# A Mamba layer with an expert stage on eight cores: the first stage's order of work is changed

## The diff under test

The blocks of `w_in` for xi are loaded and cast first, those for z behind them, and both token halves are loaded near the start. A list (`FIRST`) orders the 64 pieces of TensorE's first stage: xi tiles in both halves, three z pieces for each pair of xi tiles in the second half of the list, and the other 20 z pieces between the parts of the prelude. The convolution on VectorE works on 1024 tokens at a time with three `xi_pad` buffers. The spreading of the taps (`cwd`) is moved from VectorE to GpSimd, which also makes the two bias rows one after the other, and stores the cast weights in groups. z of the first segment passes through a ring in place of x's staging buffer. The wait for everything of the first stage (`after_first`) stands later on each engine. In every unit `du` is turned by eight transposes into one `psG` bank as bf16, with one evacuation of 1024 columns, in place of eight matmuls into two banks with two evacuations of 512. The casts of the tail's weights in the last segment are spread otherwise, and buffers are laid out anew in SBUF and PSUM.

```diff
-for hh in range(2):
-    TURN["tr", 0, hh] = len(TURN)
+TURN["tr", 0, 0] = len(TURN)
...
-CASTW = {LAST + (1 + k if k < 32 else 40 + 4 * (k - 32)): k for k in range(64)}
+CASTW = {LAST + (1 + k if k < 16 else 36 + 2 * (k - 16) if k < 32 else 68 + 3 * (k - 32)): k
+         for k in range(64)}
...
+def first_pieces():
+    pieces, z = [], [("z", k // 2, k % 2) for k in range(32)]
+    for q in range(8):
+        pieces += [("xi", 2 * q + k % 2, k // 2) for k in range(4)]
+        if q >= 4:
+            pieces += z[3 * q - 12:3 * q - 9]
+    return pieces + z[12:]
+FIRST = first_pieces()
+PIECE = {piece: p for p, piece in enumerate(FIRST)}
+NZ1 = 44
...
+            load_w(0)
+            load_x(1)
+            for q in range(1, NWG):
                 load_w(q)
-                if q == 5:
-                    load_x(1)
-                if q == 3:
+                if q == 2:
...
+                if q == 10:
+                    e.wait_ge(s_dtlo, 1)
+                    e.dma_start(out=wdt[65:66, :], in_=vstage[64:65, 0:DI // 2].bitcast(BF16)
+                                ).then_inc(s_lo, 16)
...
+            store_first_u(0)
+            store_first_u(4)
+            store_first_u(8)
+            for i in range(3):
+                store_first_z(i)
+            store_first_u(12)
+            e.wait_ge(s_ust, 64)
             e.wait_ge(s_wcast, NWG)
...
+            e.dma_start(out=u_sb[0][:, :], in_=u_hbm[0, 0, :, 0:SH]).then_inc(s_ul[0], 16)
...
+            def first_piece(p):
+                kind, m, c = FIRST[p]
+                e.wait_ge(s_xb, c + 1)
+                e.wait_ge(s_wcast, (8 if kind == "z" else 0) + m // 2 + 1)
+                wait(e, s_ev, p - 3)
+                for kc in range(8):
+                    mm = e.matmul(psA[p % 4][:, :], w_in_ap(kc, m + (16 if kind == "z" else 0)),
+                                  xb[:, (8 * c + kc) * CS:(8 * c + kc + 1) * CS],
+                                  start=(kc == 0), stop=(kc == 7))
+                mm.then_inc(s_in, 1)
...
-            def turn_du(g, hh):
-                out = bank(TURN["tr", g, hh])
+            def turn_du(g):
+                out = bank(TURN["tr", g, 0])[:, :].bitcast(BF16)
                 e.wait_ge(s_du, g + 1)
-                for k in range(4):
-                    mm = e.matmul(out[:, k * 128:(k + 1) * 128],
-                                  du[:, (4 * hh + k) * 128:(4 * hh + k + 1) * 128],
-                                  ident[:, :], start=True, stop=True)
+                for k in range(NTB):
+                    mm = e.transpose(out[:, k * 128:(k + 1) * 128],
+                                     du[:, k * 128:(k + 1) * 128], ident[:, :])
...
+            e.wait_ge(s_idld, 16)
+            for p in range(NZ1 + 1):
+                first_piece(p)
+                if p + 1 < NZ1 and FIRST[p + 1][:1] + FIRST[p + 1][2:] == ("xi", 0) \
+                        and FIRST[p + 1][1] % 2 == 0 and FIRST[p + 1][1] >= 4:
+                    for dc in (FIRST[p + 1][1] - 4, FIRST[p + 1][1] - 3):
+                        project_x(dc)
+            project_x(12)
+            project_x(13)
+            first_piece(NZ1 + 1)
+            project_x(14)
+            first_piece(NZ1 + 2)
+            project_x(15)
+            first_piece(NZ1 + 3)
+            e.wait_ge(s_xdbl, NPRO)
+            e.wait_ge(s_lo, 16)
             for hh in range(2):
                 raw_dt(0, hh)
+            for p in range(NZ1 + 4, NZ1 + 7):
+                first_piece(p)
             turn_bc(0)
-            for half in range(8):
-                spread_c(0, half)
-            for hh in range(2):
-                turn_du(0, hh)
+            first_piece(NZ1 + 7)
+            for k in range(4):
+                spread_c(0, 2 * k)
+                spread_c(0, 2 * k + 1)
+                first_piece(NZ1 + 8 + 2 * k)
+                first_piece(NZ1 + 9 + 2 * k)
+            turn_du(0)
+            for p in range(NZ1 + 16, len(FIRST)):
+                first_piece(p)
+            e.wait_ge(s_ev, len(FIRST))
...
+            def silu_u(dc):
+                e.wait_ge(s_conv, dc + 1)
+                if dc == 0:
+                    e.wait_ge(s_xb, 2)
+                e.activation(out=ub[:, dc * SH:(dc + 1) * SH],
                              in_=cacc[dc % 2][:, :], func=AF.Silu,
                              bias=cb[:, dc:dc + 1]).then_inc(s_u, 1)
-            for q in range(2):
+            def take_first(p):
+                kind, m, c = FIRST[p]
+                e.wait_ge(s_in, p + 1)
+                if kind == "xi":
+                    wait(e, s_conv, m - 2)
+                    e.activation(out=xi_pad[m % 3][:, 3 + c * CS:3 + (c + 1) * CS],
+                                 in_=psA[p % 4][:, :], func=AF.Copy).then_inc(s_ev, 1)
+                else:
+                    k = 2 * m + c
+                    if k >= 16:
+                        e.wait_ge(s_zst[k // 4 % 4], 16)
+                    e.activation(out=zr[:, k % 16 * CS:(k % 16 + 1) * CS],
+                                 in_=psA[p % 4][:, :], func=AF.Silu).then_inc(s_ev, 1)
...
+            p, cast = 0, 3
+            for q in range(8):
+                for k in range(4 if q < 4 else 7):
+                    take_first(p)
+                    p += 1
+                for k in range(2 if q else 1):
+                    if cast < NWG:
+                        cast_w(cast)
+                        cast += 1
+                if q >= 1:
+                    silu_u(2 * q - 2)
+                    silu_u(2 * q - 1)
+            while cast < NWG:
+                cast_w(cast)
+                cast += 1
+            silu_u(14)
+            silu_u(15)
...
+            for p in range(NZ1, NZ1 + 4):
+                take_first(p)
             for hh in range(2):
                 take("dt", 0, hh)
             softplus(0, 0)
+            e.activation(out=acol[:, :], in_=alst[:, :],
+                         func=AF.Exp).then_inc(s_aexp, 1)
             softplus(0, 1)
+            for p in range(NZ1 + 4, NZ1 + 7):
+                take_first(p)
             take("bt", 0, 0)
-            for half in range(8):
-                take("c", 0, half)
-            for hh in range(2):
-                take("tr", 0, hh)
+            take_first(NZ1 + 7)
+            for k in range(4):
+                take("c", 0, 2 * k)
+                take("c", 0, 2 * k + 1)
+                take_first(NZ1 + 8 + 2 * k)
+                take_first(NZ1 + 9 + 2 * k)
+            take("tr", 0, 0)
+            for p in range(NZ1 + 16, len(FIRST)):
+                take_first(p)
             e.wait_ge(s_aneg, 1)
+            after_u(e)
...
-            for it in range(NPRO):
-                for dc in range(NDC):
-                    xp = dc % 2
-                    xip, cc = xi_pad[xp], cacc[xp]
-                    i = it * 16 + dc
-                    e.wait_ge(s_xi, i + 1)
-                    wait(e, s_u, i - 1)
-                    own.mark(e.tensor_copy(xip[:, 0:3], tailsb[:, dc * 3:(dc + 1) * 3]))
+            e.wait_ge(s_cwhl, 5)
+            for dc in range(NDC):
+                xip, cc = xi_pad[dc % 3], cacc[dc % 2]
+                e.wait_ge(s_ev, PIECE["xi", dc, 1] + 1)
+                wait(e, s_u, dc - 1)
+                own.mark(e.tensor_scalar(cc[:, :], xip[:, 0:SH],
+                                         cw[:, dc * 4:dc * 4 + 1], None, ALU.mult))
+                own.mark(e.tensor_copy(tailsb[:, dc * 3:(dc + 1) * 3], xip[:, SH:SH + 3]))
+                for k in (1, 2, 3):
                     own.settle()
-                    own.mark(e.tensor_copy(tailsb[:, dc * 3:(dc + 1) * 3],
-                                           xip[:, CS:CS + 3]))
-                    own.mark(e.tensor_scalar(cc[:, :], xip[:, 0:CS],
-                                             cw[:, dc * 4:dc * 4 + 1], None, ALU.mult))
-                    for k in (1, 2, 3):
-                        own.settle()
-                        t = e.scalar_tensor_tensor(
-                            cc[:, :], xip[:, k:k + CS],
-                            cw[:, dc * 4 + k:dc * 4 + k + 1], cc[:, :],
-                            ALU.mult, ALU.add)
-                        if k < 3:
-                            own.mark(t)
-                    t.then_inc(s_conv, 1)
-                    if it == 0:
-                        spread_taps(dc)
-                    if it == 0 and dc == 6:
-                        cast_x(1)
-                    if it == 0 and dc == 3:
-                        e.wait_ge(s_wxp, 16)
-                        e.tensor_copy(wxp[:, :], vstage[:, :]).then_inc(s_dvew, 1)
-                    if it == 1 and dc == 1:
-                        cast_wdt()
-                    if it == 1 and dc == 3:
-                        spread_d()
-                        e.wait_ge(s_wg, 16)
-                        e.tensor_copy(wgb[:, :], wgst[:, :]).then_inc(s_k, 1)
-                e.wait_ge(s_xp, it + 1)
```

(174 more changed lines are left out.)

146 lines of the change are left out of this document (52 added, 94 removed).

## The program it belongs to

```python
xz = x @ in_proj_w                       # 1024 -> 2 * 2048
xi, z = split(xz, 2)
xi = silu(causal_depthwise_conv(xi, conv_w, taps=4) + conv_b)
x_dbl = xi @ x_proj_w                    # -> dt rank 64, B 16, C 16
dt = softplus(x_dbl[:64] @ dt_proj_w + dt_proj_b)
h[t] = exp(dt[t] * A) * h[t-1] + dt[t] * u[t] * B[t]     # u = xi, 16 states for each channel
y = sum_n h * C + u * D
new = (y * silu(z)) @ out_proj_w
fg = sigmoid(x @ fg_w + fg_b)
x = layernorm(x + fg * x + (1 - fg) * new)
x = layernorm(x + best_p(x) * (x @ We + be))   # 8 logits, softmax, the best one's probability
```

## Baseline

| quantity | value |
|---|---|
| time, three executions | 3126.6, 3059.29, 3120.46 us |
| time of the profiled execution | 3064.09 us |
| its span, slowest core | 3062.7 us |
| spans of the eight cores | 3046.3 to 3062.7 us |
| busy: VectorE, TensorE, GpSimd, ScalarE | 2810.0, 2476.4, 2470.3, 2245.2 us |
| mean granted TensorE clock, slowest core | 0.936 of full |
| HBM read, written | 209.48 MB, 103.06 MB |

### One profiled run, no edit

One profiled execution on the slowest core, in us unless ns is written; L12 is line 12 of the kernel. 1 busy time (PEld: TensorE's weight loads), 2 busy tenths in 40 slices (PEclk: granted clock), 3 DMA queues, 4 the chain that ended last, 5 costly groups with the idle time before them and its releaser, 6 DMA issues.

```text
span 3062.7 us, 56767 instructions; the slowest of 8 cores (3046.3 to 3062.7 us)
## 1 busy us (share of the span) xinstructions
PE 2476.4 (81%) x16928; PEld 1259.4 (41%) x16928; DVE 2810.0 (92%) x1826; ACT 2245.2 (73%) x3006; POOL 2470.3 (81%) x1203
## 2 busy tenths in 40 slices
PE   4768887887788888877888888777588888889997
PEld 1323444444334444444344444443344444444443
DVE  3888999999999999999999999999899999998855
ACT  3448888788888888788888888888677776655643
POOL 1337999999989999999899999998799999974300
PEclk9987999999979999999699999996799999999999
DMA  8843222113232111122221221222655553437542
GB/s 225 274 124 80 88 62 65 56 60 102 63 87 90 59 55 63 56 86 71 85 92 54 65 66 52 85 77 64 191 132 133 160 135 91 119 118 239 179 142 86
DMA packets 304259, 316.24 MB, mean 103 GB/s; under 512 B 119930, under 2 KB 226458, under 8 KB 303517
## 3 DMA queue, kind: packets, MB, share of 16 engines
q1 hardware_dynamic: 299806, 299.49, 33.3%
q0 software_dynamic: 4160, 13.12, 1.4%
HBM read 209.48 MB, written 103.06 MB: 102 GB/s over the span
## 4 chain that ended last, share of the span: by engine, by line
issue 29%; DVE 28%; PE 19%; ACT 12%; DMA 7%; POOL 3%; SPq 1%; DVEq 1%; ACTq 0%; POOLq 0%
DVE hb L1700 23%; ACT da L1454 4%; PE psP L1231 4%; PE psb L1114 3%; PE psP L1198 3%; PE psY L1130 2%; POOL prod L1934 2%; PE psP L1188 2%; DMA wstage<-w_in 2%; DMA uc<-u_hbm 1%; ACT uc L1430 1%; DVE cacc L1615 1%; ACT L1454 1%; DVE ybf L1672 1%; PE psG L1005 1%
## 5 line engine op out<-in xcount | busy, mean ns | idle before, releaser
L1934 POOL TENSOR_TENSOR prod<-hb,warena 128x1024 bf16<-128x1024 bf16 x960 | 2049.1, 2160 | 171.4 <-DVE hb L1700 143.6
L1454 ACT ACTIVATE da<-dt,acol 128x1024 f32<-128x1024 f32 x1024 | 1169.9, 1148 | 451.7 <-DVE hb L1700 443.3
L1700 DVE TENSOR_TENSOR_SCAN hb<-da,hstate,psb 128x1024 bf16<-128x1024 f32 x512 | 1156.1, 2330 | 28.7 <-PE psb L1114 22.3
L1700 DVE TENSOR_TENSOR_SCAN hb<-da,psb 128x1024 bf16<-128x1024 f32 x512 | 1127.7, 2265 | 46.0 <-PE psb L1114 41.3
L1114 PE MATMUL psb<-warena,dut 128*128 128x128 bf16 x8192 | 662.5, 227 | 301.3 <-DVE hb L1700 283.2
L1114 PEld LDWEIGHTS psb<-warena,dut 128*128 128x128 bf16 x8192 | 520.3, 101 | 702.4 <-issue 663.8
L1130 PE MATMUL psY<-prod,ident 128*128 128x512 bf16 x2048 | 650.0, 401 | 36.1 <-DVE ybf L1672 32.7
L1005 PE MATMUL psG<-xb,wsl 128*128 128x512 bf16 x1536 | 406.4, 385 | 15.3 <-ACT dut L1376 9.3
L1005 PEld LDWEIGHTS psG<-xb,wsl 128*128 128x128 bf16 x1536 | 149.9, 99 | 212.0 <-issue 44.3
L1022 PE MATMUL psG<-xip,csl 128*128 128x512 bf16 x768 | 210.4, 392 | 22.5 <-ACT zpre L1416 11.5
L1051 PE MATMUL psG<-xb,wsl 128*128 128x512 bf16 x768 | 191.8, 383 | 6.7 <-ACT dt L1336 4.5
(11 more groups left out here) (141 smaller groups left out, 2580.1 us busy)
## 6 DMA issues: line engine op xcount, KB each, us to landing
wsl<-w_hbm SPq DMA_DIRECT2D x96, 256.0 KB, 3.2
wsl<-y_hbm SPq DMA_DIRECT2D x96, 256.0 KB, 3.6
wstage<-w_in SPq DMA_DIRECT2D x16, 1024.0 KB, 15.3
usb<-u_hbm SPq DMA_DIRECT2D x64, 256.0 KB, 3.0
zsb<-z_hbm SPq DMA_DIRECT2D x64, 256.0 KB, 3.9
y_hbm<-ybf SPq DMA_DIRECT2D x64, 256.0 KB, 2.8
Lt<-x_tm SPq DMA_DIRECT2D x32, 512.0 KB, 5.0
out_tm<-Lt SPq DMA_DIRECT2D x32, 512.0 KB, 3.2
```

Source lines behind the costliest of these rows:

```text
L1454: e.activation(out=da[i % NDA][:, :], in_=dt32[g % 2][:, :], func=AF.Exp, scale=acol[:, dc * 16 + n:dc * 16 + n + 1]).then_inc(s_da, 1)
L1700: e.tensor_tensor_scan(hb[Q % 2][:, (n % GN) * SH:(n % GN + 1) * SH], da[i % NDA][:, :], psb[i % 2][:, :], hstate[:, col:col + 1] if sh el ...
L1934: e.tensor_tensor(prod[i % NPR][:, :], hb[(i // GN) % 2][:, n % GN * SH:(n % GN + 1) * SH], warena[:, 16384 + n * SH:16384 + (n + 1) * SH] ...
```

## A guess before measuring

VectorE was taken to set the pace from first scan to last, so gains lay mostly ahead of 237 us: 29 us there plus 5 at the units' borders, 34 from 3,064, gave 3,030 us, range 2,995 to 3,070.

## On the chip

Change in run time: -0.78%.

The changed kernel took 3033.03, 3033.33, 3035.45 and 3040.09 us, the kernel before 3059.28 and 3059.29 us; two executions of before (3120.46 and 3126.6) and one of the changed kernel (3127.43, with half of its cores at a granted clock of 0.87 in place of 0.94) took some 2 to 3% longer and are left out. The ratio is 0.9922 with a 95% interval of 0.9898 to 0.9946. Of 3059.3 us that is 24 us less (17 to 31): a small gain, within 2%.

What follows compares the result with a forecast made beforehand.

Steps and rivals of the forecast that it cites:

- The sum of 34 us: Whole kernel: 29 us won ahead of the first scan plus 5 us at the units' borders, taken from 3,064 us.
- Nothing in the change shortens a scan, so what it can win lies ahead of 237 us, plus a little at the units' borders.: Scan stage: VectorE sets the pace with 1,024 scans of about 2.3 us, so gains lie almost wholly before them.
- One bank instead of two may give back 5 us.: Units' borders: of 63.7 us spent waiting for psb, turning du through one bank may give back 5 us.
- The last silu comes near 162 us, some 50 us earlier.: End of the first stage's convolution: starting near 45 us, its last silu comes near 162 us in place of 213.3.
- A pair of blocks should be set by ScalarE and VectorE in turn: First stage's cycle: these two engines set 12 us a pair, then 16 us with z pieces from the fifth pair on.
- From the last silu to the first scan I expect about 46 us in place of 24.: Prelude: twenty z pieces at 2 us each and eight spreads of C lengthen this stretch to about 46 us.
- The first scan starts near 208 us.: End of the prelude: the first scan starts near 208 us in place of 237.0, 29 us won.
- The strongest way to the other side: First stage and prelude: GpSimd's taps and bias rows slow the convolution, z pieces run at half clock; kernel near 3,095 us.

## Afterwards

### Why the prediction was right in direction and wrong in its mechanism

The direction and the range held: 3,030 us (2,995 to 3,070) was forecast, about 3,035 us measured. That closeness is luck. The sum of 34 us booked 29 to the first stage and 5 to the units' borders, and the two terms missed in opposite directions: the first stage, its prelude and the new layout together gave no gain, and the scans' stage gave the 24 us.

- **The step that failed first: "Nothing in the change shortens a scan, so what it can win lies ahead of 237 us, plus a little at the units' borders."** A scan was not shortened, but VectorE's waits between the scans were: from 72.3 to 41.7 us between 300 and 2700 us.
- **Main cause.** The 24 us come from the scans' stage. With du turned through one PSUM bank alone the old kernel got 19 us faster (ratio 0.9937, 0.9907 to 0.9967), or 24 us without one long execution of eight; with the tail's weight casts spread otherwise alone, 8.6 us (0.9972, 0.996 to 0.9985); with the first stage, prelude and layout alone it was 4.6 us slower, with zero at the interval's edge (1.0015, 0.9999 to 1.003). The product is 0.9924 (0.991 without that execution), the whole change measured 0.9922.
- **"One bank instead of two may give back 5 us."** The place was right (waits for psb at a unit's turning of du), the size about four times too small, 19 us or more measured. The forecast saw one bank turn less; it missed that du's halves took both banks of psG in one step, so that TensorE, which works in order, stood for two evacuations ahead of the scans' own matmuls, and the next tile stood for du's: 25.6 us of TensorE's waits were for du's evacuation, 0.7 with one bank. That run also put transposes for matmuls and one evacuation for two, and no run takes these apart.
- **The casts had no term in the sum.** The spread of the tail's weight casts was in the diff, but the sum put it at nothing. In the old kernel ScalarE waited 20.6 us for the loads ahead of these casts; with the new spread alone it waited 3.5 us, and the kernel got 8.6 us faster.
- **"The last silu comes near 162 us, some 50 us earlier."** It came at 188.4 us, 25 us earlier (24 by median over the cores). The step that failed is "A pair of blocks should be set by ScalarE and VectorE in turn", 12 us a pair and 16 with z pieces. Its terms one after the other would give about 19 and 25 us (two convolutions 10.4, four evacuations 2.4, casts 3.8, silus 2.6, z pieces 6), so 12 and 16 rest on an overlap that it doesn't work out. A turn lasted 20.7 us: 13.3 us of TensorE's pieces, then 5.5 us in which it stood for ScalarE's two casts and silu, then the projection of about 2 us. TensorE's place in the cycle was left out, since each engine's busy time alone fits into 16 us. The turns without z pieces, booked at 12 us, took 15.2 to 16.6 us for the same reason, with 5.5 us of the same wait in each. With the projection put one pair later and nothing else changed, the last silu came 13 us earlier by median and the kernel got 10 to 12 us faster.
- **"From the last silu to the first scan I expect about 46 us in place of 24."** Nearly right: 41.9 us in place of 23.8 by median. From 195 to 230 us the z pieces took 1.73 us each, at a granted clock of 1.00, where 2 us were booked.
- **"The first scan starts near 208 us."** It started at 230.3 us in place of 237.0, 22 us late: the silu's error carried on, less the 4 us by which the prelude was shorter than booked. Even this lead of 6.7 us does not last: the second scan starts 7.8 us after the first, 3.7 us in the old kernel. There ScalarE made its first exps while VectorE still spread B; now the exps come behind the last z pieces, and the evacuations that TensorE needs for the second scan behind the exps. At the first finished unit the lead is 2.9 us on the slowest cores and 1.5 by median. The timeline of the changed kernel's ScalarE shows that row:

```profile
227.10 0.60 ACT L1325 ACTIVATE xs<-psA 128x512 bf16<-128x512 f32 x1 [1.13 <-PE psA L979]
227.72 1.28 ACT L1531 ACT_TABLE_LOAD   x1
229.01 2.19 ACT L1531 ACTIVATE da<-dt,acol 128x1024 f32<-128x1024 f32 x2
231.60 2.19 ACT L1531 ACTIVATE da<-dt,acol 128x1024 f32<-128x1024 f32 x2 [0.40 <-DMA z_hbm<-xs]
233.69 0.57 ACT L1396 ACTIVATE spx<-psG 128x512 f32<-128x512 f32 x1
```

- **The strongest way to the other side** named GpSimd's taps and bias rows beside the convolution. The convolution did lengthen: 48 accumulating instructions took 71.3 us where 48 at the median of 1.285 would take 61.7, so 10 us. It was less than feared, and partly hidden in VectorE's own waits (43.3 us for the silus). The half clock came only for the prelude's first pieces (0.50 from 185 to 190 us, 0.67 from 190 to 195); from 195 to 230 us they ran at 1.00.

### What to carry to other kernels

In this first stage, a chain of engines that each work in order, the period wasn't the largest busy time but a loop of waits through two of them: write down one turn with each engine's order, and look for work put ahead of what the next engine waits for. Where a pool of PSUM banks is shared by turns, count for each step how many banks its users take at once; here a user that took both stopped TensorE, and with it what VectorE, the bottleneck, needed from TensorE. Check a wait on all cores before an experiment is sized by it, and split a bundled change by parts before the gain is credited to the part with the largest diff. Two traces of one execution each can lie several us further apart than the kernels do, so take sizes from all executions and places from the traces.

### What the runs showed of the hardware

VectorE's convolution slows while GpSimd computes, and GpSimd with it. VectorE's timeline in the changed kernel, beside GpSimd's at the second of these stretches:

```profile
143.36 4.06 DVE L1678 SCALAR_TENSOR_TENSOR cacc<-xi_pad,cw,cacc 128x1024 bf16<-128x1024 bf16 x3
...
161.02 6.30 DVE L1678 SCALAR_TENSOR_TENSOR cacc<-xi_pad,cw,cacc 128x1024 bf16<-128x1024 bf16 x3
```

```profile
161.02 1.04 POOL L1968 COPY bstage<-bstage 1x1024 bf16<-1x1024 bf16 x1
...
163.22 1.04 POOL L1937 TENSOR_TENSOR cwd<-ident,cwhi 128x512 bf16<-128x512 bf16 x1
164.22 2.02 POOL L1937 TENSOR_TENSOR cwd<-ident,cwlo 128x512 bf16<-128x512 bf16 x1
```

Three instructions took 6.30 us beside GpSimd and 4.06 us where it ran nothing (from 142 to 150 us), and of GpSimd's own two equal ones the second took 2.02 us in place of 1.04; between 131 and 136 us, with VectorE idle, four of them took 1.05 us each. The Trainium skill, SBUF — State Buffer, section "SBUF: two separate sides", describes an SBUF port pair that these two engines share as an exclusive lock, so that one blocks the other for a whole instruction. The lengthening on both sides agrees with that; no run here took GpSimd's work away to prove it.

In both kernels the first unit's work ran at half clock (granted 0.50, 1.2 GHz, from 240 to 260 us). Before the change TensorE was busy 1.0 of the 5 us from 210 to 215, and from 215 us on the clock was 0.50. In the changed kernel TensorE kept busy until 227 us and the clock stayed at 1.00 until 230; then TensorE was busy 0.1 of 5 us, and from 235 us on the clock was 0.50 too:

```profile
225.00:230.00 5.00, 3.09 (x20) 1.30 (x17) 0.00 (x0) 3.47 (x4) 0.00 (x0) 1.00 0.26 99
230.00:235.00 5.00, 0.10 (x1) 0.10 (x1) 2.29 (x1) 4.60 (x7) 2.12 (x1) 0.59 0.43 98
235.00:240.00 5.00, 3.62 (x14) 1.27 (x13) 1.90 (x1) 4.22 (x8) 0.00 (x0) 0.50 0.55 176
```

The columns are the stretch in us and its length, the busy time of TensorE's matmuls, its weight loads, VectorE, ScalarE and GpSimd (instructions in brackets), the granted clock, the DMA engines' busy share and GB/s. A fuller prelude put the half clock off and did not avoid it.
